# The end of an adjacency unit moves into the next run of logits

## What was changed

The last eight chunks of a unit (`TAIL_RX`) are computed in the next slot, between the logits of its run. The other chunks of the unit are spread over all 16 steps of transposes and attention. Groups 0 and 1 of the transposes come behind the second logits. VectorE scales a unit at the start of the next slot, behind the evacuation and the division of the attention sums; nothing stands between window search and mask any more. ScalarE's 16 copies per slot stand in groups of 2, 2, 3, 2, 2, 1, 2, 1 and 1 before, between and behind its eight large instructions (two exponentials, two counts, two shortfalls, two counts); before, they stood behind the exponentials in groups of 3, 1, 2, 1, 5, 1 and 3.

```diff
+    TAIL_RX = 8
         def rx_units(p):
             p += 1
-            return [2 * p, 2 * p + 1] if p < FILL else [p + FILL] if p + FILL < PAIRS else []
+            if not 0 <= p < PAIRS - FILL:
+                return []
+            return [2 * p, 2 * p + 1] if p < FILL else [p + FILL]
 # ScalarE, slot
                 if p + 1 < PAIRS:
+                    transposed(2)
                     exp(s, p + 1, 0)
+                    transposed(2)
                     exp(s, p + 1, 1)
                     transposed(3)
                     act.wait_ge(t0_ready, gp + 1)
                     below(s, p + 1, 0, 0)
-                    transposed(1)
+                    transposed(2)
                     act.drain()
                     below(s, p + 1, 1, 0).then_inc(g0_ready, 1)
                     transposed(2)
...
                     shortfall(s, p + 1, 1).then_inc(f_ready, 1)
-                    transposed(5)
+                    transposed(2)
 # VectorE, settled and slot
                 window_search(pr % 3)
-                between()
                 v_.tensor_copy(DONE, OK)
...
                     attended(s, p - 2)
+                if rx_units(p - 1):
+                    scaled(s, rx_units(p - 1)[-1])
                 if len(units) == 2:
                     scaled(s, units[0])
 # TensorE, slot
+                tail = chunks(s, p - 1)[-TAIL_RX:]
+                own = chunks(s, p)[:-TAIL_RX]
                     for i in range(2 * NCH):
                         logits(s, p + 1, i)
+                        if behind and i == 1:
+                            transposes(s, p - 1, 0)
+                            transposes(s, p - 1, 1)
                         if i > 0:
-                            propagated(1)
+                            for rc in tail[i - 1:i] if i < 2 * NCH - 1 else tail[i - 1:]:
+                                propagate(*rc)
...
                 if behind:
+                    share = len(own) // 16
+                    extra = len(own) - 16 * share
+                    at = 0
+                    for n in range(16):
+                        if n >= 2:
+                            transposes(s, p - 1, n)
+                        take = share + (1 if n % 2 == 0 and n // 2 < extra else 0)
+                        for rc in own[at:at + take]:
+                            propagate(*rc)
+                        at += take
+                        if n > 0:
+                            attend(s, p - 1, n - 1)
                     attend(s, p - 1, 15)
```

More of the change, by code:

```diff
@@ L670, in window_open, with settled @@
                 dve.drain()
-            def settled(s, pr, reg, between):
+            def settled(s, pr, reg):
                 window_search(pr % 3)
-                between()
                 v_.tensor_copy(DONE, OK)
@@ L697, in slot @@
                     attended(s, p - 2)
+                if rx_units(p - 1):
+                    scaled(s, rx_units(p - 1)[-1])
                 if len(units) == 2:
                     scaled(s, units[0])
-                def between():
-                    if units:
-                        scaled(s, units[-1])
                 if 0 <= p < PAIRS:
@@ L709, in slot @@
                     window(s, p, 1)
-                    settled(s, p, reg, between)
+                    settled(s, p, reg)
                     mask(s, p)
-                else:
-                    between()
             def features_again():
@@ L875, in attend, with chunks @@
                 last.then_inc(tiles_used, 1)
+            def chunks(s, p):
+                return [(s, r, c) for r in rx_units(p) for c in range(ACH)]
             def slot(s, p):
-                rx = [(r, c) for r in rx_units(p) for c in range(ACH)]
+                tail = chunks(s, p - 1)[-TAIL_RX:]
+                own = chunks(s, p)[:-TAIL_RX]
                 behind = p >= 1
[L882 to L886, removed]
                 if p + 1 < PAIRS:
@@ L890, in slot @@
                         logits(s, p + 1, i)
+                        if behind and i == 1:
+                            transposes(s, p - 1, 0)
+                            transposes(s, p - 1, 1)
                         if i > 0:
-                            propagated(1)
[L893 to L897, removed]
-                if behind:
+                            for rc in tail[i - 1:i] if i < 2 * NCH - 1 else tail[i - 1:]:
+                                propagate(*rc)
+                else:
+                    for rc in tail:
+                        propagate(*rc)
+                    if behind:
+                        transposes(s, p - 1, 0)
+                        transposes(s, p - 1, 1)
+                if behind:
+                    share = len(own) // 16
[6 more added lines that the diff above has]
+                        for rc in own[at:at + take]:
+                            propagate(*rc)
+                        at += take
+                        if n > 0:
+                            attend(s, p - 1, n - 1)
                     attend(s, p - 1, 15)
-                propagated(len(rx))
+                else:
+                    for rc in own:
+                        propagate(*rc)
             for s in range(STEPS):
```

## What the kernel has to compute

```python
def top_p_attention(X):                       # X: 4096 x 128
    logits = (X @ W1.T @ W2.T) @ (X @ W3.T).T
    probs = softmax(logits)
    # per row: keep the largest probabilities until 0.9 is covered
    A = probs * mask
    return A / A.sum(-1)

R = S + eye(N); R = R / R.sum(-1)
for n in range(2):
    A = top_p_attention(Xa)
    Xf = R @ Xf
    Xa = A @ Xa
    Z = Z + Xf @ U1[n].T + Xa @ U2[n].T
h = layernorm(X + Z)
```

## The kernel as it stood

| | before |
|---|---|
| median of 3 runs | 2694.26 us (2691.17 to 2696.08) |
| profiled execution: own time, span | 2691.85 us, 2690.0 us |
| PE (TensorE) matmul busy | 1787.0 us (66%) |
| PEld (weight load) busy | 1549.7 us (58%) |
| DVE (VectorE) busy | 1966.8 us (73%) |
| ACT (ScalarE) busy | 1291.7 us (48%) |
| POOL (GpSimd) busy | 1133.0 us (42%) |
| mean granted TensorE clock | 0.839 of full |

### Profiler output for the unedited kernel

How to read it: one execution, slowest core, us unless ns; L and a number is a source line. 1 busy time by engine, 2 the same in 40 slices (tenths; PEclk the granted TensorE clock), 3 DMA queues, 4 the chain that set the end, 5 groups by cost and what they waited for, 6 DMA issues and landing times.

```text
span 2690.0 us, 39068 instructions
## 1 busy us (share of the span) xinstructions
PE 1787.0 (66%) x11872; PEld 1549.7 (58%) x11872; DVE 1966.8 (73%) x4994; ACT 1291.7 (48%) x1090; POOL 1133.0 (42%) x2528
## 2 busy tenths in 40 slices
PE   4766777777777732667578577773777777725737
PEld 1556666766666631556446566662776666614736
DVE  5367777777777778787455777777777777787777
ACT  2445555555555521565245455551555555515512
POOL 0253555555555520554015355552455554515502
PEclk9887888888888876888799788986888888968869
DMA  1442222221221200100035122220222222100101
GB/s 44 118 135 62 62 58 63 67 60 59 63 60 56 64 28 20 33 1 1 13 90 167 52 65 66 65 66 18 62 66 66 65 66 66 58 0 1 40 30 32
DMA packets 160128, 148.35 MB, mean 55 GB/s; under 512 B 17280, under 2 KB 157824, under 8 KB 159872
## 3 DMA queue, kind: packets, MB, share of 16 engines
q1 hardware_dynamic: 159872, 145.49, 18.5%
HBM read 141.23 MB, written 4.19 MB: 54 GB/s over the span
## 4 chain that ended last, share of the span: by engine, by line
issue 51%; POOLq 41%; POOL 3%; DVE 3%; PE 1%; DVEq 1%; ACT 0%
POOLq L211 39%; POOL stats L231 2%; POOLq L233 1%; PE pv L873 1%; DVE win L530 0%; POOLq L336 0%; POOL stats L258 0%; POOL stats L257 0%; POOLq L324 0%; DVE cand L533 0%; POOL stats L323 0%; POOL stats L334 0%; PE lg L926 0%; PE aux L862 0%; DVEq L459 0%
## 5 line engine op out<-in xcount | busy, mean ns | idle before, releaser
L389 ACT ACTIVATE junk<-e,stats 128x4096 uint8<-128x4096 f32 x128 | 474.8, 3709 | 244.6 <-POOL stats L231 237.0
L380 ACT ACTIVATE e<-e,stats 128x4096 f32<-128x4096 f32 x64 | 237.4, 3709 | 625.5 <-DVE stats L518 625.5
L873 PE MATMUL pv<-xaE,pt 128*128 128x129 f32 x2048 | 333.9, 316 | 229.8 <-ACT pt L413 225.2
L873 PE MATMUL pv<-hE,pt 128*128 128x129 f32 x2048 | 331.1, 314 | 229.6 <-ACT pt L413 225.2
L413 ACT ACTIVATE pt<-aux 128x512 f32<-128x512 f32 x512 | 290.2, 589 | 387.4 <-PE aux L862 379.6
L873 PEld LDWEIGHTS pv<-xaE,pt 128*128 128x128 f32 x2048 | 302.5, 227 | 249.2 <-ACT pt L413 188.2
L873 PEld LDWEIGHTS pv<-hE,pt 128*128 128x128 f32 x2048 | 300.0, 225 | 248.3 <-ACT pt L413 190.7
L533 DVE MAX8 cand<-win 128x8 f32<-128x256 f32 x1152 | 405.1, 413 | 21.6 <-issue 0.4
L862 PE MATMUL aux<-ident,e 128*128 128x128 f32 x2048 | 352.1, 302 | 59.7 <-DVE e L686 59.7
L530 DVE SCALAR_TENSOR_TENSOR win<-e,sm 128x1024 f32<-128x1024 f32 x288 | 369.9, 1285 | 22.6 <-issue 0.9
L831 PE MATMUL lg<-k_hi,q 128*128 128x512 f16 x512 | 210.1, 410 | 253.6 <-DVE e L511 251.5
(11 more groups left out here) (214 smaller groups left out, 2140.2 us busy)
## 6 DMA issues: line engine op xcount, KB each, us to landing
s_ring<-in_adj_t SPq DMA_DIRECT2D x1024, 128.0 KB, 2.1
xf_rows<-rx_pair SPq DMA_DIRECT2D x16, 128.0 KB, 2.1
e<-xf_rows SPq DMA_DIRECT2D x1, 2048.0 KB, 8.2
out<-e SPq DMA_DIRECT2D x8, 256.0 KB, 2.3
k_hi<-in_u_t SPq DMA_DIRECT2D x4, 64.0 KB, 3.9
win<-in_w_tt SPq DMA_DIRECT2D x2, 64.0 KB, 2.9
ident<-in_ident SPq DMA_DIRECT2D x1, 64.0 KB, 9.5
win<-in_w_t SPq DMA_DIRECT2D x2, 32.0 KB, 2.8
```

The costliest lines, as they stand in the source:

```text
L380: last = a_(buf[:], buf[:], ACT.Exp, bias=m["negm"][:, v:v + 1], scale=LS, accum_out=m["z"][:, v:v + 1])
L389: return a_(junk[:], ring(s, 2 * pr + v)[:], ACT.Sign, bias=m[f"t{n}"][:, v:v + 1], scale=-1.0, accum_out=m[f"g{n}"][:, v:v + 1])
L873: last = mm(pv[:, DE * v:DE * v + D + 1], pt[q % 2][:, P * j:P * (j + 1)], row_tile(srcE[s], t, D + 1), start=t == 0, stop=t == T - 1)
```

## Measured

Slower: a run takes 6.4% more time than it did.

| | before | after |
|---|---|---|
| median | 2692.72 us of 4 runs (2688.75 to 2696.08) | 2866.78 us of 4 runs (2862.17 to 2867.93) |
| ratio, 95% interval | 1 | 1.0644 (1.0624 to 1.0663) |
| span of the profiled execution | 2690.0 us | 2860.4 us |
| DVE busy | 1966.8 us | 1968.3 us |
| ACT busy | 1291.7 us | 1289.0 us |

What follows compares the result with a forecast made beforehand. VectorE was taken to set the 70 us slot, about 60 without its wait; the mask delaying GpSimd's threshold made it 72.5. Roughly 3 us in some 24 slots, with smaller losses and gains, gave +45: 2735 us, range 2580 to 2800.

Steps and rivals of the forecast that it cites:

- the collision: GpSimd's clip, due at 748, falls inside VectorE's mask, which starts at about 747.1; one mask instruction takes 4.48 us.
- the wait before the mask: VectorE's wait for TensorE's last adjacency chunk, 160.0 us in 15 first-pass waits, 9.35 in the slot read, goes away.
- the lateness of the second exponential: On ScalarE, two copies ahead of it, behind attention products and chunks, delay the second exponential by an estimated 5 us.
- one more copy: On ScalarE, one more copy between the counts adds 0.6 us, so the shortfalls reach GpSimd at about 745.
- when the threshold appears: On GpSimd, the second threshold appears only when the mask ends, near 756.
- the 72.5 us forecast for a slot: After the late threshold, two 3.7 us counts, last two copies, last attention and next logits give slots of about 72.5 us.
- the sum: Roughly 3 us more in some 24 slots, a little lost without chunks, retried windows gaining: about +45 us in all.
- The slots without chunks of their own: Slots without adjacency chunks were forecast to lose a little too, no size given.
- windows that are searched again: Slots with a retried window were forecast to gain back VectorE's wait, some 10.7 us each in the first pass.
- The rival that was named: GpSimd's clip slips in ahead of the mask: slots about 65 us, kernel about 2590 us; faster overall given 0.42.
- what keeps the mask clear: VectorE's wait for the last adjacency chunk, 9.35 us in the slot read, was said to keep the mask clear of GpSimd.

## Looking back

### Why the prediction named the collision but missed its size

**The main cause.** The change made the kernel slower, 2866.78 us against 2692.72, because two of ScalarE's copies were put between the two exponentials. The second exponential opens the chain exponential, threshold, counts and shortfalls, second threshold, counts, last copy, last attention step, next logits, and that chain sets the length of a slot. With nothing but these two copies moved behind the second exponential, the changed kernel took 2583.46 us: 283 us less, and 4% below the kernel before. The other half of the change, the chunks in the next run of logits, is a gain: alone it took 2589.32 us. The copies and early transposes alone, put into the kernel before, took 2854.41 us.

**Right: the wait before the mask goes away, and GpSimd meets the mask instead.** The prediction said that the mask, 9.35 us earlier, would run into the instructions that make the second threshold. The changed kernel shows it: in the one slot read of each kernel the mask starts 45.6 us after the first exponential instead of 54.7, two GpSimd instructions of 0.2 us took 1.21 and 4.25 us under it, and from the arrival of the shortfalls to the clip, the last instructions on the way to the second threshold, 8.04 us passed instead of 2.99. With VectorE made to wait for the threshold ahead of its mask, the changed kernel took 2768.44 us, 98 us less.

**Wrong in size: the lateness of the second exponential.** The prediction estimated 5 us, from attention products and chunks ahead of the copies. It was 9.7 us (start 771.46, statistic written at 761.73). From there to the shortfalls another 1.6 us were added (33.4 us instead of 31.8), where 0.6 was forecast for one more copy. So the shortfalls reached GpSimd 48.9 us after the first exponential, where about 43 was forecast and 37.6 was measured before. Two things were left out of the 5 us. The first own chunk of a unit must wait for VectorE to scale the unit before, since both use the same PSUM sums, and the scaling had just been moved behind the evacuation: TensorE stood 3.46 us in front of the transposes that ScalarE wanted. And the matmuls after this wait ran slower: 12 recorded chunk matmuls in 2.93 us, where 8 took 1.05 just before it, at a granted clock of 0.57 in the 4 us behind the wait.

**Wrong in size: when the threshold appears.** The prediction put it at the end of the mask, because it had the shortfalls ahead of the mask and only the last instructions under it. With the shortfalls arriving inside the mask, only two of the nine instructions got through under it and the other seven followed behind it, so the next counts began at 813.71, 3.3 us after the mask's end at 810.44. This is most of the difference between the 72.5 us forecast for a slot and the 76.5 us read.

**Wrong: the sum.** The prediction took about 3 us in some 24 slots and let windows that are searched again give much of it back, for 45 us in all. Counted from first exponential to first exponential, the 21 slots with one adjacency unit, attention work and no repeated search rose from 68.8 to 76.6 us on average, 163 us together; this is nearly the whole loss. The slots without chunks of their own were said to lose a little: one late in the first pass went from 61.7 us (first exponentials at 1134.26 and 1195.98) to 74.4 (1206.99 and 1281.38), so the chain through ScalarE and GpSimd does not need them to be late. The three slots with a repeated search did gain, 26 us together.

**The range.** 2580 to 2800 us did not hold 2866.78, and with 0.52 for slower against 0.42 for faster the direction was hardly more than even. The rival that was named, a clip ahead of the mask with slots of 65 us, is what the kernel does with the two copies moved: 64 us in the slot read and 2583.46 us in all, where 65 and 2590 were named. It was not what the change did.

**Wrong: what keeps the mask clear.** The prediction said that VectorE's wait for the chunks kept the mask clear of GpSimd, and laid the collision to taking it away, with the late exponential beside it. I still held this in the experiments, and expected the new places of the copies, put into the kernel before with chunks and scaling untouched, to cost at most 100 us. They cost 165 us (2854.41 against 2689.69 us measured beside it). There the wait shrank from 9.35 to 1.92 us in the slots read without being touched, and the mask met the clip. With the chunks moved alone the wait is gone as well, but the second exponential is on time, and in all of the 21 slots the threshold is through about 1 to 5 us ahead of the mask. So the late exponential decides whether the mask meets the threshold. How late it is counts for less: with the copies alone it was 5.4 us, close to the forecast, and those slots took 76.0 us all the same.

The two halves do not add up to the whole: -100 and +165 us against +174. With the copies in their new places the wait that the chunks were moved for is mostly gone by itself, so that half finds little left to gain.

What stays open: how the 185 us between the kernel with the mask held back and the kernel with the two copies moved split between TensorE's 3.46 us, its slower matmuls, the plain order of the copies and the holding back. Only a part of the first was tried: with five chunks moved behind the first attention step the second exponential came 1.9 us sooner on average, which gave 46 us with the mask held back and nothing that shows without that.

### What to carry to other kernels

When an in-order engine feeds two consumers, put the instruction that opens the longest chain first, and the copies that only have to keep another engine going behind it: two copies of 0.6 us, waiting for transposes, held up everything behind them by 9.7 us per slot. Before a wait is removed, look at what the waiting engine does next and whom that will hit, and check that what was moved does not become the releaser of something near the front of the chain. And run the two halves of a change apart where that can be done: here one half gained 100 us and the other lost 165.

### What the runs showed of the hardware

A short GpSimd instruction that met the mask, a VectorE instruction of 4.48 us that reads the same tile twice, took until that one ended, and only one got through for each mask instruction: in the changed kernel the first mask instruction held one GpSimd instruction and the second held the next for 4.25 us, instead of 0.2. So a chain of nine small instructions moved by two steps in 8.88 us. When the shortfalls came 1.7 us earlier, still inside the mask, the chain's end came 0.2 us earlier. A chain that was nearly through was held as well: in the kernel with the two copies moved, the last two instructions of the chain, 0.75 us when nothing is in their way, took 9.00 us in a slot where the mask had started 0.36 us before them.

TensorE's granted clock was 0.83 of full between 764 and 804 us of the changed kernel, and 0.70 between 804 and 824, where it waited 2.3 to 6.9 us at a time for copies:

```profile
764.00:804.00 40.00, 30.22 (x228) 29.45 (x228) 33.59 (x105) 23.49 (x19) 12.98 (x29) 0.83 0.24 67
804.00:824.00 20.00, 9.23 (x50) 8.75 (x51) 6.44 (x2) 10.46 (x10) 14.33 (x32) 0.70 0.09 27
```

The columns are the stretch, its length, the busy time of PE, PEld, DVE, ACT and POOL, the granted clock, the DMA share and GB/s. Behind such waits eight recorded attention matmuls took 2.09 us, and 1.06 us in steady work: the two levels of 1.2 and 2.4 GHz. The late chain makes part of the work on it slower as well.
